# An attention block over 16 images on one core: another start, another queue for loads and stores, and another order of side work

### What is the reference?

```python
xt = x.reshape(B, C, N).transpose(0, 2, 1)                     # B=16, C=512, N=1024
qkv = (xt @ W_qkv + b_qkv).reshape(B, N, N_HEADS, 3 * D_K)     # 8 heads, D_K=64
q, k, v = jnp.split(qkv, 3, axis=-1)
attn = softmax(jnp.einsum('bihd,bjhd->bhij', q, k) * SCALE)
res = jnp.einsum('bhij,bjhd->bihd', attn, v).reshape(B, N, 512) @ W_out + b_out + xt
...
y = relu6(einsum('rc,bc->br', w_guide, mean(res over tokens)))
y = relu6((einsum('cr,br->bc', w_fuse, y) - bn_mean) * rsqrt(bn_var + eps) * bn_gamma + bn_beta)
out = res + y[:, :, None, None]
```

### Which lines change?

- Start: the small vectors are loaded through ScalarE's queue, the third chunk of x gets a buffer of its own, the weight split comes first on VectorE, and TensorE takes up each quarter of x and weights as it is ready. The split of the output weights and the constants of the gate move into the first seam, by quarters.
- The load of `acc` and the store of the result are issued by ScalarE in place of SyncE, at other units.
- The shift is an fp32r matmul with an fp32r identity in place of an fp32 transpose.
- The tables and the seam order the side work anew.

```diff
-QK_EARLY_AT = {11: (0,), 12: (1,), 13: (2,), 14: (3,), 15: (4, 5)}
-QK_AT = {i: (1, i) for i in range(QK_PARTS)}
+QK_EARLY_AT = {11: (0, 1, 2,), 12: (3,), 15: (4, 5,)}
+QK_LAST_AT = {9: (0,), 10: (1,), 11: (2,), 14: (3, 4,), 15: (5,)}
+QK_AT = {0: (0, 1,), 2: (2,), 3: (3,), 4: (4,), 5: (5,)}
...
-COPY1_AT, COPY0_AT = 1, 9
+COPY1_AT, COPY0_AT = 1, 10
...
-OUT_AT |= {(7, u): (2, m // 4, m % 4) for m, u in enumerate((0, 1, 2, 5, 6, 8, 9, 10))}
-TAIL_OUT_AT = {(h, u): (PAIRS - 1, h, m) for h in range(2) for m, u in enumerate((7, 8, 9, 10))}
+             (2, 0): ((7, 0), (7, 1), (7, 2), (7, 6)), (2, 1): ((7, 7), (7, 8), (7, 10), (7, 12))}
+TAIL_SLOTS = {(3, 0): ((0, 7), (0, 8), (0, 9), (0, 10)), (3, 1): ((1, 7), (1, 8), (1, 10), (1, 11))}
...
-SUM_SPLIT, DEN, RCP = (9, 18), (12, 22), (15, 25)
-BOTTOM, JOIN, NORM, RES = (15, 19), (16, 20), (19, 29), (23, 32)
-X_LOAD_AT = {6: (7, 8, 13), 7: (0, 7)}
-X_AT = {6: (11, 14), 7: (3, 7)}
+SUM_SPLIT = (10, 16)
+DEN = (12, 22)
+RCP = (14, 25)
+BOTTOM = (15, 18)
+JOIN = (16, 22)
+NORM = (19, 29)
+RES = (23, 34)
+X_LOAD_AT = {6: (9, 11, 13,), 7: (0, 8,)}
+X_AT = {6: (11, 14,), 7: (5, 7,)}
...
-GATE_AT = {(1, 13): ("gate1",), (2, 0): ("gate2",)}
-ADD_GATE_AT = {(2, 3): 0, (2, 6): 1, (2, 9): 2, (2, 12): 3}
-STORE_AT = {(2, 4): 0, (2, 7): 1, (2, 10): 2, (2, 13): 3}
-ACC_AT = {(2, 15): 0, (3, 0): 1, (3, 1): 2, (3, 2): 3}
+GATE_AT = {(1, 14): ("gate1",), (2, 0): ("gate2",)}
+ADD_GATE_AT = {(2, 1): 0, (2, 2): 1, (2, 10): 2, (2, 13): 3}
+STORE_AT = {(2, 4): 0, (2, 6): 1, (2, 11): 2, (2, 13): 3}
+ACC_AT = {(2, 7): 0, (2, 11): 1, (3, 0): 2, (3, 2): 3}
...
-SEAM = [("qk", 0), ("pv", STEPS - 3), ("v", 0, 0), ("pv", STEPS - 2), ("v", 0, 1), ("pv", STEPS - 1), ("v", 1, 0),
-        ("v", 1, 1), ("v", 2, 0), ("max", 0), ("v", 2, 1), ("den",), ("max", 1), ("v", 3, 0), ("max", 2), ("v", 3, 1),
-        ("max", 3), ("qk", 1), ("v", 4, 0), ("v", 4, 1), ("max", 4), ("v", 5, 0), ("max", 5), ("v", 5, 1), ("max", 6),
-        ("v", 6, 0), ("max", 7), ("v", 6, 1), ("max", 8), ("qk early",), ("shift",), ("max", 9), ("v", 7, 0),
-        ("max", 10), ("v", 7, 1), ("max", 11)]
+SEAM = [("qk", 0), ("pv", STEPS - 3), ("v", 0, 0), ("v", 0, 1), ("pv", STEPS - 2), ("pv", STEPS - 1), ("v", 1, 0),
+        ("v", 1, 1), ("max", 0), ("v", 2, 0), ("v", 2, 1), ("den",), ("max", 1), ("max", 2), ("v", 3, 0),
+        ("v", 3, 1), ("max", 3), ("qk", 1), ("v", 4, 0), ("v", 4, 1), ("v", 5, 0), ("max", 4), ("max", 5),
+        ("qk early",), ("max", 6), ("v", 5, 1), ("max", 7), ("v", 6, 0), ("v", 6, 1), ("max", 8), ("max", 9),
+        ("shift",), ("v", 7, 0), ("max", 10), ("v", 7, 1), ("max", 11)]
...
-        top = sb("top", [P, 2, KT])
-        ident = sb("ident", [P, P])
+        top = sb("top", [P, 2, KT], F32R)
+        ident = sb("ident", [P, P], F32R)
...
-                if k >= 2:
-                    sp.wait_ge(x_lo_pool, k - 1)
-                    sp.wait_ge(x_lo_dve, k - 1)
+                if k == 3:
+                    sp.wait_ge(x_lo_pool, 1)
+                    sp.wait_ge(x_lo_dve, 1)
                 sp.dma_start(first_x_raw[k], x_v[0][:, k, :]).then_inc(first_x_loaded[k], 16)
                 if k == 3:
                     sp.wait_ge(w_lo_done, 1)
                 sp.dma_start(w_raw[k], wq_v[:, k, :]).then_inc(w_loaded[k], 16)
-                if k == 0:
-                    load_vectors()
...
+            def store(b, m):
+                act.wait_ge(y_done, b * CK + m + 1)
+                act.dma_start(out_v[b][:, m, :], acc[:, m, :]).then_inc(stored[m], 16)
+
+            def load_acc(b, m, prev):
+                if prev:
+                    act.wait_ge(stored[m], b * 16)
...
+                act.dma_start(acc[:, m, :], x_v[b][:, m, :]).then_inc(acc_loaded[m], 16)
...
                 for i in range(part * n, part * n + n):
+                    if not prev and i % 3 == 0:
+
+                        pe.wait_ge(x_lo_dve if half else x_lo_pool, i // 3 + 1)
+                        pe.wait_ge(w_lo_done, i // 3 + 1)
                     done = mm(side_bank(("qk", h, half)), *terms[i], start=(i == 0), stop=(i == len(terms) - 1))
...
-                nc.tensor.transpose(side_bank(("shift", h, half))[0:4, 0:P], top[:, h % 2, 4 * half:4 * half + 4],
-                                    ident[:, :]).then_inc(shift_ps, 1)
+                mm(side_bank(("shift", h, half))[0:4, 0:P], top[:, h % 2, 4 * half:4 * half + 4], ident[:, :],
+                   start=True, stop=True).then_inc(shift_ps, 1)
...
-            pe.wait_ge(w_lo_done, CK)
             seam(0, 0, False)
```

More of the change, by code:

```diff
@@ L41 @@
 MAX_UNITS = 2 * KT
-MAX_AT = {4 + i: i for i in range(12)}
-MAX_LATE_AT = {i: 12 + i for i in range(4)}
+MAX_AT = {4: (0,), 5: (1,), 6: (2,), 7: (3,), 8: (4,), 9: (5,), 10: (6,), 11: (7,), 12: (8,), 13: (9,), 14: (10,), 15: (11,)}
+MAX_LATE_AT = {0: (12,), 1: (13,), 2: (14,), 3: (15,)}
 SHIFT1_AT, SHIFT0_AT = 5, 13
-COPY1_AT, COPY0_AT = 1, 9
-OUT_AT = {(h, u): (*of, m) for h, of in {3: (0, 0), 4: (0, 1), 5: (1, 0), 6: (1, 1)}.items()
-          for m, u in enumerate((7, 8, 9, 10))}
-OUT_AT |= {(7, u): (2, m // 4, m % 4) for m, u in enumerate((0, 1, 2, 5, 6, 8, 9, 10))}
@@ L70 @@
-GATE_W_AT, GATE_KEPT_AT = (0, 3), (0, 15)
+COPY1_AT, COPY0_AT = 1, 10
+OUT_SLOTS = {(0, 0): ((3, 7), (3, 8), (3, 9), (3, 10)), (0, 1): ((4, 7), (4, 8), (4, 9), (4, 10)),
+             (1, 0): ((5, 7), (5, 8), (5, 9), (5, 10)), (1, 1): ((6, 7), (6, 8), (6, 9), (6, 10)),
+             (2, 0): ((7, 0), (7, 1), (7, 2), (7, 6)), (2, 1): ((7, 7), (7, 8), (7, 10), (7, 12))}
+TAIL_SLOTS = {(3, 0): ((0, 7), (0, 8), (0, 9), (0, 10)), (3, 1): ((1, 7), (1, 8), (1, 10), (1, 11))}
+OUT_AT, TAIL_OUT_AT = ({at: (*of, m) for of in slots for m, at in enumerate(slots[of])}
+                       for slots in (OUT_SLOTS, TAIL_SLOTS))
@@ new lines @@
+SUM_SPLIT = (10, 16)
[7 more added lines that the diff above has]
+X_AT = {6: (11, 14,), 7: (5, 7,)}
+X_BESIDE, X_EARLY = 4, 5
+GATE_AT = {(1, 14): ("gate1",), (2, 0): ("gate2",)}
+ADD_GATE_AT = {(2, 1): 0, (2, 2): 1, (2, 10): 2, (2, 13): 3}
+STORE_AT = {(2, 4): 0, (2, 6): 1, (2, 11): 2, (2, 13): 3}
+ACC_AT = {(2, 7): 0, (2, 11): 1, (3, 0): 2, (3, 2): 3}
+GATE_W_AT, GATE_KEPT_AT = (0, 5), (0, 15)
@@ L71 @@
+REST_AT = tuple(("v", kt, 0) for kt in range(KT - PAIRS, KT))
 SET_UP_AT = {(0, 7): "guide", (0, 8): "fuse", (0, 9): "b_res"}
 FIRST = 4 * UNITS
-SEAM = [("qk", 0), ("pv", STEPS - 3), ("v", 0, 0), ("pv", STEPS - 2), ("v", 0, 1), ("pv", STEPS - 1), ("v", 1, 0),
-        ("v", 1, 1), ("v", 2, 0), ("max", 0), ("v", 2, 1), ("den",), ("max", 1), ("v", 3, 0), ("max", 2), ("v", 3, 1),
-        ("max", 3), ("qk", 1), ("v", 4, 0), ("v", 4, 1), ("max", 4), ("v", 5, 0), ("max", 5), ("v", 5, 1), ("max", 6),
-        ("v", 6, 0), ("max", 7), ("v", 6, 1), ("max", 8), ("qk early",), ("shift",), ("max", 9), ("v", 7, 0),
-        ("max", 10), ("v", 7, 1), ("max", 11)]
+SEAM = [("qk", 0), ("pv", STEPS - 3), ("v", 0, 0), ("v", 0, 1), ("pv", STEPS - 2), ("pv", STEPS - 1), ("v", 1, 0),
[3 more added lines that the diff above has]
+        ("shift",), ("v", 7, 0), ("max", 10), ("v", 7, 1), ("max", 11)]
@@ L92, in beside @@
     if u in MAX_LATE_AT:
-        items.append(("max", h, MAX_LATE_AT[u]))
+        items += [("max", h, i) for i in MAX_LATE_AT[u]]
     if u in MAX_AT and h + 1 < HEADS:
-        items.append(("max", h + 1, MAX_AT[u]))
+        items += [("max", h + 1, i) for i in MAX_AT[u]]
     if u == SHIFT1_AT:
@@ L100, in beside @@
     if u in QK_AT and h + 1 < HEADS:
-        items.append(("qk", h + 1, *QK_AT[u]))
+        items += [("qk", h + 1, 1, part) for part in QK_AT[u]]
     if u in QK_EARLY_AT and h + 2 < HEADS:
@@ L146, in side_order @@
         yield from beside(h, u)
-        if h + 1 == HEADS and u in QK_EARLY_AT:
-            yield from (("qk", 0, 0, part) for part in QK_EARLY_AT[u])
+        if h + 1 == HEADS and u in QK_LAST_AT:
+            yield from (("qk", 0, 0, part) for part in QK_LAST_AT[u])
         if u in X_AT.get(h, ()):
@@ L268, in attention_block_kernel @@
         consts_done = sem("consts_done")
+        ident_done = sem("ident_done")
         tr_ps = sem("tr_ps")
@@ L365, in attention_block_kernel @@
         wout_raw = flat[:, 3 * C:3 * C + PAIRS * C]
-        first_x_raw = [flat[:, 6 * C:6 * C + TOK], res[:, :, :].rearrange("p a n -> p (a n)")] * 2
+        first_x_raw = [flat[:, 6 * C:6 * C + TOK], *(t[:, :, :].rearrange("p a n -> p (a n)") for t in (res, gate_w)),
+                       flat[:, 6 * C:6 * C + TOK]]
         guide_raw, fuse_raw = res[:, 0, :], res[:, 1, :]
+        ident_raw = p_sum[:, 0:P]
         guide_t = gate_w[:, 0, :].rearrange("p (k r) -> p k r", k=CK)
@@ L502, in load_gate_w @@
                 sp.dma_start(gate_w[:, :, :], gate_dram).then_inc(gate_in, 16)
-            def store(b, m):
-                sp.wait_ge(y_done, b * CK + m + 1)
-                sp.dma_start(out_v[b][:, m, :], acc[:, m, :]).then_inc(stored[m], 16)
             def attention(b, first, end, prev):
```

(109 more changed lines are left out.)

### Where does the old version spend its time?

How to read it: one execution, slowest core, us unless ns; L and a number is a source line. 1 busy time by engine, 2 the same in 40 slices (tenths; PEclk the granted TensorE clock), 3 DMA queues, 4 the chain that set the end, 5 groups by cost and what they waited for, 6 DMA issues and landing times.

```text
span 4458.8 us, 79782 instructions
## 1 busy us (share of the span) xinstructions
PE 4147.0 (93%) x17448; PEld 3206.9 (72%) x17448; DVE 3527.1 (79%) x6097; ACT 3166.5 (71%) x5893; POOL 3169.0 (71%) x2504
## 2 busy tenths in 40 slices
PE   7999999999999999999999999999999999999997
PEld 5777777777777777777777777777777777777775
DVE  6878878788787887878878788787887878788786
ACT  5767767678676786767767677676776767777676
POOL 3867867678676785767867678676786767767676
PEclk9999999999999999999999999999999999999998
DMA  3323223232232322323223232232322323232231
GB/s 102 71 61 93 58 55 95 63 87 59 60 89 66 86 57 66 83 66 89 61 65 79 62 93 63 66 79 57 95 60 71 81 57 88 64 77 73 60 86 50
DMA packets 243790, 322.81 MB, mean 72 GB/s; under 512 B 107952, under 2 KB 109488, under 8 KB 243248
## 3 DMA queue, kind: packets, MB, share of 16 engines
q1 hardware_dynamic: 225968, 285.37, 25.4%
q10 hardware_dynamic: 17280, 31.46, 2.2%
HBM read 113.26 MB, written 34.60 MB: 33 GB/s over the span
## 4 chain that ended last, share of the span: by engine, by line
PE 61%; DMA 12%; DVE 10%; issue 8%; ACT 6%; SPq 1%; POOL 1%; DVEq 1%; ACTq 0%; POOLq 0%
PE ps_p L1130 11%; PE ps_p L1162 8%; PE ps_s L1192 8%; PE ps_s L1193 7%; PE ps_o L1211 7%; PE ps_o L1206 7%; PE ps_p L1113 6%; DMA k_twice<-q_both 4%; PE ps_s L1149 4%; DMA q_shift<-q_shift 3%; DVE top_half L934 3%; ACT p_raw L781 3%; DVE ps_t L989 2%; DVE acc L952 2%; DMA rcp_dram<-rcp_sp 1%
## 5 line engine op out<-in xcount | busy, mean ns | idle before, releaser
L607 POOL TENSOR_TENSOR p_lo<-p_raw,p_hi 128x512 fp32r<-128x512 f32 x1792 | 2289.7, 1291 | 822.4 <-ACT p_raw L781 779.9
L934 DVE TENSOR_REDUCE top_half<-ps_p 128x1 f32<-128x512 f32 x2048 | 1407.2, 687 | 482.4 <-PE ps_p L1162 468.3
L767 ACT ACTIVATE p_hi<-ps_s 128x512 fp32r<-128x512 f32 x2048 | 1223.8, 598 | 664.5 <-PE ps_s L1193 633.9
L989 DVE TENSOR_TENSOR ps_t<-ps_t,p_raw 128x512 f32<-128x512 f32 x1536 | 1062.3, 692 | 83.7 <-ACT p_raw L781 75.0
L781 ACT ACTIVATE p_raw<-ps_s 128x512 f32<-128x512 f32 x1792 | 1067.2, 596 | 2.3 <-POOL p_lo L607 1.1
L1192 PE MATMUL ps_s<-q_both,k_twice 128*128 128x512 f32 x2048 | 825.6, 403 | 121.1 <-DMA q_shift<-q_shift 92.1
L1162 PE MATMUL ps_p<-k_twice,q_both 128*128 128x512 f32 x2048 | 843.3, 412 | 97.9 <-DMA q_both<-qk_low 30.5
L1211 PE MATMUL ps_o<-p_lo,vv 128*128 128x512 f32 x2048 | 819.7, 400 | 28.3 <-POOL p_lo L607 27.8
L1206 PE MATMUL ps_o<-p_hi,vv 128*128 128x512 f32 x2048 | 818.8, 400 | 0.0
L1193 PE MATMUL ps_s<-q_shift,k_low 65*128 65x512 f32 x2048 | 817.5, 399 | 0.0
L1162 PEld LDWEIGHTS ps_p<-k_twice,q_both 128*128 128x128 f32 x2048 | 389.3, 190 | 313.1 <-DVE acc L952 98.6
(11 more groups left out here) (105 smaller groups left out, 5433.1 us busy)
## 6 DMA issues: line engine op xcount, KB each, us to landing
k_twice<-q_both SPq DMA_DIRECT2D x512, 128.0 KB, 2.3
acc<-in_x_dram SPq DMA_DIRECT2D x66, 512.0 KB, 6.2
k_low<-qk_low SPq DMA_DIRECT2D x256, 128.0 KB, 2.3
q_both<-qk_low SPq DMA_DIRECT2D x256, 128.0 KB, 2.2
q_shift<-q_both SPq DMA_DIRECT2D x256, 128.0 KB
side<-rcp_dram SPq DMA_DIRECT2D x256, 128.0 KB, 3.3
out_dram<-acc SPq DMA_DIRECT2D x64, 512.0 KB, 2.9
gate_w<-in_x_dram ACTq DMA_DIRECT2D x75, 256.0 KB, 2.8
```

The lines of the kernel that those rows point to most:

```text
L607: nc.gpsimd.tensor_tensor(out=p_lo[:, g % LO_BUFS, :], in0=p_raw[:, g % RAW_BUFS, :], in1=p_hi[:, g % HI_BUFS, :].bitcast(F32), op=ALU.sub ...
L767: nc.scalar.activation(p_hi[:, g % HI_BUFS, :], ps_s[:, g % SCORE_BANKS, :], ACT.Exp, scale=SCALE).then_inc(p_hi_done, 1)
L934: nc.vector.tensor_reduce(out=top_half[:, 4 * half + block, kh:kh + 1], in_=side_bank(("max", h, i)), op=ALU.max, axis=AX_X).then_inc(max_ ...
L989: nc.vector.tensor_tensor(out=p_sum[:, :] if kt == KT - 1 else ps_t[:, :], in0=ps_t[:, :], in1=p_raw[:, g % RAW_BUFS, :], op=ALU.add).then ...
```

### How fast was the old version?

| what | value |
|---|---|
| time, median of 3 runs | 4472.16 us (4466.95 to 4480.25) |
| profiled execution's own time | 4460.62 us |
| its span | 4458.8 us |
| TensorE matmul busy | 4147.0 us, 93% |
| VectorE busy | 3527.1 us, 79% |
| ScalarE busy | 3166.5 us, 71% |
| GpSimd busy | 3169.0 us, 71% |
| mean granted TensorE clock | 0.985 of full speed |
| stretch 0 to 26 us: TensorE busy, bytes moved | 0.13 us, 225 GB/s |
| stretch 1240 to 1280 us: TensorE busy, bytes moved | 35.57 us, 118 GB/s |

### What was expected?

The prediction took TensorE, busy 93% of the span, as the bound, so matmul time and waits before matmuls count. Terms 50 + 25 + 7 - 14 = 68 us off 4472 gave 4405 us, range 4355 to 4465.

### Did it help?

Change in run time: -0.78%.

The changed kernel takes 4434.25 us (4428.26 to 4454.78) against 4470.12 us for the kernel before: a ratio of 0.9922, 95% interval 0.9906 to 0.9939, or about 35 us less. All later ratios are likewise to the kernel before on the same chip, because chips differ: its median was 4450.57 us on the chip of the first four experiments and 4457.46 us on that of the last two.

What follows compares the result with a forecast made beforehand.

Steps and rivals of the forecast that it cites:

- Loads and stores on ScalarE's queue: Steady loop: 50 of the scores' 92.1 us wait for the shift row go; ScalarE's extra issues cost 14 us.
- The new order of side work: Seam and early projection parts: waits, such as the row-maximum matmul's 97.9 us, move in both directions; nothing counted.
- The shift in fp32r: 256 shift transposes of 271 ns fall to 100 to 150 ns each on TensorE; 25 us less counted.
- The start: Before and in the first projection: earlier issue and work by quarters save about 7 us.
- The way to the other side: Issues and gate additions delay exponentials 4 us per batch, new order adds 1: about 4490 us; chance of slower 0.12.

Runs made afterwards that it cites:

- the first four experiments: Changed kernel with one part undone each: order, loads and stores, fp32r shift, vectors on ScalarE; ratios 1.0113, 0.9795, 0.9933, 0.9922.
- the last two: Accumulator loads and stores cut to 128 of 1024 columns, on ScalarE's queue (changed kernel) or SyncE's at old units; ratios 0.9651 and 0.9665.

### Why was the prediction right, and right for the wrong reasons?

The forecast was 4405 us, 68 us less than before, as a sum of four terms. Measured were 35 us less, 4434.25 us: direction and range held, but the two largest parts, the queue and the order, were misjudged and cancelled: 85 us less and 57 us more leave 28 us. That this fell into the range is luck. The main cause of the measured gain is the new order of side work, worth 85 us: with the old order of side work, loads and stores put back alone, the kernel takes 4495.82 us, a ratio of 1.0113 in place of 0.9922. About 57 us of that are given back by the loads and stores on ScalarE's queue: with these put back on SyncE at their old units, the kernel takes 4357.18 us, a ratio of 0.9795. Times of runs on different chips are compared by their ratios to the kernel before on the same chip.

- **Loads and stores on ScalarE's queue: forecast 50 us less for the shift row's wait and 14 us more for ScalarE's issues; measured 57 us more. This is the step that failed, with its sign.** It put the whole wait of the scores for the shift row, 6 us per batch, down to the loads in SyncE's queue, and asked nothing about the other copies. About half of that wait, 3.2 us per batch, stood in head 3 behind the loads, and that half did go: with ScalarE's queue and the old order the wait fell from 92.1 to 53.0 us in all. But the wait of the row maximum for the low part of the queries rose from 30.5 us to 101.6 us with ScalarE's queue and the old order, and to 106.9 us in the changed kernel. Most of the rise to 106.9, 3.3 us per batch, is in head 3, where the loads, once on a queue of their own, run beside the copies of the keys that come ahead of the loads in SyncE's order: such a copy took 7.07 us, against a median of 2.6. The rest of the rise is at the seam, and stays when the loads are small. The cost is the bytes: with an eighth of them loaded and stored, and the rest left out, the two ways give the same time to within about 16 us (4298.45 and 4303.14 us, ratios 0.9651 and 0.9665), and the wait in head 3 is gone. ScalarE's issues, 0.34 to 0.37 us each, are as many and stand at the same units in that run, so they don't make the 57 us; what little they cost can't be told from nothing. The Trainium skill, "DMA: Bandwidth & Descriptors", section "Issuing engines are not separate DMA queues", states that transfers started by different engines run on the same 16 DMA engines and interleave, and that starting them from several engines saves only the time of the issue. The trace agrees, with the 7.07 us; what it adds is that one queue's order had protected the copies ahead of the loads.
- **The new order of side work: forecast nothing, measured 85 us less.** The prediction saw the waits at the seam and counted changes both ways as zero. With the old order, other parts as changed, the scores waited 53.0 us for the shift row, and the row maximum 34.5 us for VectorE's output additions and 26.6 us for copies of the keys; with the new one 19.7, 19.2 and 9.9 us. The shift row's part is at the end of the seam: the old order sends the next head's keys and queries off just ahead of the shift row, which then comes 2.9 us late in each batch; the new one sends them earlier, and the wait is gone. Other waits grew, so idle time as a whole fell by 49 us between the two profiles, which are of different chips. With loads and stores on SyncE at the old units, the rest of the change gives 0.9795, or 91 us, which agrees and doesn't rest on the new units of loads and stores. How the 85 us divide among the seam and the tables wasn't tried one by one.
- **The shift in fp32r: forecast 25 us less from 271 to 100 to 150 ns; measured 5 us, between 6 us more and 16 us less.** The size of the matmul was off: 226 ns, a gain of 45 to 50 ns each, or 11 to 13 us of busy time. With the transpose put back alone the ratio is 0.9933 against 0.9922, inside the interval.
- **The start: forecast 7 us less, measured 1.6 us more.** The middle loads were issued earlier, but ScalarE issued the vectors until 14.97 us, the longest issue 6.31 us, and split the first x at 16.26 us in place of 4.26 us; the last loads, which wait for that split, were issued 7 us later than before. (The load that the prediction puts at 15.4 us is the last of x; that of the weights is issued at 15.76 us.) With the vectors put back on SyncE the first value matmul comes at 25.5 us in place of 32.65 us, against 31.07 us in the kernel before: earlier issue and work by quarters save 5.6 us, and the new place of the vectors ate it. The whole time, with an interval of 11 us to each side, doesn't show this.
- **The price of a wait** was left out. After a wait of 2.62 us the next eight matmuls ran at half the clock, which added about 1.6 us. With it goes that the run with loads and stores on SyncE has 26 to 40 us less of busy matmul time than the three kernels with ScalarE's queue and the new order, at a mean clock of 0.987 in place of 0.979 to 0.982, as well as shorter waits.
- **The way to the other side** was added up wrong: 4 us and 1 us per batch are 75 us over 15 batches, and with the 25 and 7 us still gained that gives about 4515 us, not 4490. It names the gate additions, now bunched in head 2; the scores' wait for the exponentials in the changed kernel is 13.8 us in all, about 1 us per batch and not 4.

### What carries over to other kernels?

Giving a large transfer another queue may move a wait and not remove it; ask which small copies the old queue kept ahead of the transfer, since those may now run beside it, as here at 7.07 us in place of 2.6. Look for the wait that replaces the one you remove, in the same stretch of the same trace. In a queue with a fixed order, send off what is needed later only behind what is needed next: here that was 2.9 us per batch at the seam. And keep an engine that has first work to do free of many tiny transfers at the start: here their issues held ScalarE until 14.97 us.

### What did the runs show that was not expected?

- The issue of one small vector on ScalarE took 6.31 us behind four others and beside the large loads; the issues of those four took 0.48 to 0.64 us. On SyncE, with fewer large loads ahead, the same issue took 2.03 us. What holds an issue wasn't tried.
- Cutting the bytes of loads and stores to an eighth, with the rest of the residual and of the result left out, took 121 us off the changed kernel, though no wait of TensorE is put down to one of these transfers.
- An fp32r matmul of 128 columns with 4 stationary columns took 226 ns in the records, an fp32 transpose of the same size 271 to 276 ns: much nearer than one would take from 512-column matmuls at 0.23 us apart.
